# One unit per load: expert weights in six 8 KB slots where three of 16 KB held two units each

## The chip, the cores and the metric

The kernel runs on one core of a Trainium2 chip. The metric is the device time of one execution in microseconds (us), as the median of several runs. The engines are named as the profile names them: PE is TensorE with its matmuls, PEld its weight loads, DVE is VectorE, ACT is ScalarE, POOL is GpSimd, SP is SyncE, which issues most DMAs here. Every engine runs its own instructions in order and waits on semaphores for the others.

## The reference

Four layers run over 96 nodes of 1024 features: an attention layer over a graph, a mixture of eight experts, a graph convolution, and a product in quantized integers. The change lies in the second, which holds most of the weights. Cut to that layer:

```
def _moe_forward(x, centroid, Wg, bg, W1, b1, W2, b2):   # E=8 experts, K=2, D=1024, H=2736
    d2 = sum(x*x) + sum(centroid*centroid) - 2.0 * (x @ centroid.T)
    w, sel = top_k(sqrt(max(d2, 1e-12)), K);  w = softmax(w)
    we = zeros((T, E)).at[arange(T)[:, None], sel].add(w)
    for e in range(E):
        h = silu(xs @ Wg[e] + bg[e]) * (xs @ W1[e] + b1[e])
        out = out + we[:, e:e + 1] * (h @ W2[e] + b2[e])
```

Every expert is computed for all 96 nodes, so all of Wg, W1 and W2 (8 x 3 x 1024 x 2736 numbers of 4 bytes, 269 MB) passes through the core once.

## The kernel before

**Units.** The hidden width of an expert (2736) is cut into three groups (`GROUPS`, line 41) of 1024, 1024 and 688 columns. The work goes in steps t = 0 to 24. Step t computes the gate and up products of one group (`wide`, units j = 0 to 3 from Wg and j = 4 to 7 from W1) and then the down products of the group before it (`down`, j = 8 to 11 from W2). A unit is two blocks of 128 rows, `UNIT` = 2048 numbers (8 KB) in each partition, 1 MB in all; in the narrow group it is 0.69 MB, and the last down units of an expert hold 0.5 and 0.2 MB. Step 0 has only the eight wide units and step 24 only four down units, so there are 8 + 23 x 12 + 4 = 288 units. An expert is three steps: s = 1 (second group), s = 2 (third, narrow group) and s = 3, which is already the first group of the next expert.

**Four stages, one behind the other.** SP loads a piece of raw float32 weights into a slot of `ring`. ACT (`split`, line 723) rounds a unit to a high part `w_hi`. DVE (`split`, line 1061) subtracts it from the raw values and gets the low part `w_lo`. PE (`wide` line 1450, `down` line 1464) multiplies: high by high, high by the low part of x, and low by high, four matmuls of each. `w_hi` and `w_lo` have four buffers (`UNITS`), so ACT may be at most four units ahead of PE: it waits until `s_unit` says that PE is done with unit u - 4.

**The slots.** A load brings two units (2 MB) into one of `RAW` = 3 slots of 16 KB in each partition. ACT waits for the load (`s_full`, line 720) ahead of the even unit of the pair. Load n goes into the slot of load n - 3, and SP waits for `s_lo` (`raw_free`, line 497) until DVE has finished both units of that load.

**What else is queued on the engines in a step.** ACT: `h_high`, `silu_step`, and in s = 2 `bias_high`. DVE: `h_low`, `gated` (h_row, line 1122) between units j = 10 and 11, and in s = 2 also `rhs_maxima` behind j = 5, `rhs_scales` behind j = 9 and `bias_low` (line 1066) behind j = 11. PE begins each step with `add_biases` (line 1435), which at the start of s = 3 waits for that `bias_low`, and turns the h rows of the step before into columns (`to_columns`, line 1473) behind its first unit. POOL, once per expert, reduces the maxima (line 606) and then multiplies, clips, rounds and casts a block of the last layer's weights in `arena` (lines 611 to 618), alongside DVE.

Of the kernel before, what the change touches and what calls it, by code (L numbers as in the profile page):

```python
# [6 lines left out]
def gnn_moe_gcn_int8_kernel(nc, x_in, src_in, dst_in, etype_in, etw_in,  # L7
# [10 lines left out]
    P = 128  # L18
    N, D = x_in.shape
    KD = D // P  # L20
    HALF = D // 2
# [14 lines left out]

    SLOTS, SLOT, RAW = 8, HC * D, 3
    UNIT, UNITS = SLOT // 2, 4  # L40
    GROUPS = [range(0, 8), range(8, 16), range(16, 22)]
    NG = len(GROUPS)
# [2 lines left out]
    def group_width(g):  # L45
        return sum(CW[c] for c in GROUPS[g])
# [6 lines left out]
    def first_unit(t):  # L53

        return 0 if isinstance(t, int) and t == 0 else 12 * t - 4
# [6 lines left out]
    HSLOTS = 4  # L62
# [45 lines left out]
    with ctx:  # L108
# [3 lines left out]
        def sem(name):  # L112
            return ctx.enter_context(nc.semaphore(name))
# [135 lines left out]
        s_gcnb = sem("s_gcnb")  # L249
        s_rblk = sem("s_rblk")  # L250
        s_wt = sem("s_wt")
        s_full = [sem(f"s_full{s}") for s in range(SLOTS)]
        s_piece = [sem(f"s_piece{g}") for g in range(PIECES)]
        s_first = sem("s_first")
        s_t = sem("s_t")
# [113 lines left out]

        rhs_blocks = rhs_in.rearrange("(k p) (b n) -> b p k n", p=P, n=P)  # L370

        RAW_HALVES = {s: half_loaded(LAST[s]) // 16 for s in range(RAW)}

        def load_number(t, i):

            if isinstance(t, int) and t == 0:
                return i
            if isinstance(t, int) and t > LAST_STEP:
                return 6 * t - 6 + i
            return 6 * t - 2 + i  # L380

        def raw_slot(t, i):

            if isinstance(t, int):
                return load_number(t, i) % RAW
            return (1 + i) % RAW

        def raw_loads(e, s, i):

            t = NG * e + s  # L390
            slot = raw_slot(t, i)
            if isinstance(t, int):
                n = load_number(t, i)
                count = n // RAW + 1
                if slot == 0 and n >= RAW:
                    count += (n - 3) // 18
                if t > LAST_STEP and i == 5:
                    count += 1
            else:
                count = 6 * e + (6 * s - 2 + i) // RAW + 1  # L400
                if slot == 0:
                    count = count + e + (6 * s - 5 + i) // 18
            return 16 * (count + RAW_HALVES[slot])
# [7 lines left out]
        def unit_number(t, j):  # L411

            if isinstance(t, int) and t > LAST_STEP:
                return first_unit(t) + j - 8
            return first_unit(t) + j

        def unit_views(t, j, g):


            kind, h = j // 4, j % 2  # L420
            slot = raw_slot(t, j // 2)
            if kind == DOWN:
                n, w = len(down_chunks(g, j - 8)), D
                at = h * len(down_chunks(g, j - 8 - h)) * D
            else:
                n, w = 2, group_width(g)
                at = h * n * w
# [19 lines left out]
        def _(sp):  # L447
# [30 lines left out]
            def load_wide(e, g, a, slot, src):  # L478
                c0, w = GROUPS[g][0] * P, group_width(g)
                sp.dma_start(ring[:, slot, 0:HC * w].rearrange("p (k w) -> p k w", w=w),  # L480
                             src[e, a * HALF:(a + 1) * HALF, c0:c0 + w].rearrange("(k p) w -> p k w", p=P)
                             ).then_inc(s_full[slot], 16)

            def load_down(e, g, b, slot):
                first, last = down_chunks(g, 2 * b)[0], down_chunks(g, 2 * b + 1)[-1]
                w = sum(CW[c] for c in range(first, last + 1))
                whole, row = w // P, e * FF + first * P
                rows = W2.rearrange("e f d -> (e f) d")
                dst = ring[:, slot, :].rearrange("p (c d) -> p c d", d=D)
                sp.dma_start(dst[:, 0:whole, :], rows[bass.ds(row, whole * P), :].rearrange("(c p) d -> p c d", p=P)  # L490
                             ).then_inc(s_full[slot], 16)
                if w % P:
                    sp.dma_start(dst[0:w % P, whole, :], rows[bass.ds(row + whole * P, w % P), :]).then_inc(s_full[slot], 16)

            def raw_free(n):

                sp.wait_ge(s_lo, 2 * n - 2 * RAW + 2)

            def load_step(e, s):

                t, g = NG * e + s, s % NG
                for i in range(2):
                    raw_free(load_number(t, i))
                    load_wide(e, g, i, raw_slot(t, i), Wg[s // NG:NE])
                for i in range(2):
                    raw_free(load_number(t, 2 + i))
                    load_wide(e, g, i, raw_slot(t, 2 + i), W1[s // NG:NE])
                for i in range(2):
                    raw_free(load_number(t, 4 + i))
                    load_down(e, s - 1, i, raw_slot(t, 4 + i))  # L510
                if s == 1:

                    sp.wait_ge(s_rq, 4 * e + 1)
                    sp.dma_start(rblk, rhs_blocks[e]).then_inc(s_rblk, 16)


            half_freed(LAST[0])
            load_wide(0, 0, 0, 0, Wg)
            half_freed(LAST[1])
            load_wide(0, 0, 1, 1, Wg)  # L520
            half_freed(LAST[2])
            load_wide(0, 0, 0, 2, W1)
            raw_free(3)
            load_wide(0, 0, 1, 0, W1)
# [5 lines left out]
            for i in range(2):  # L530
                raw_free(load_number(LAST_STEP + 1, 4 + i))
                load_down(NE - 1, NG - 1, i, raw_slot(LAST_STEP + 1, 4 + i))
# [101 lines left out]
        def _(act):  # L634
# [77 lines left out]
            def split(e, s, j):  # L712

                t, kind = NG * e + s, j // 4
                g = s - 1 if kind == DOWN else s % NG
                if j % 2 == 0:
                    i = j // 2
                    act.wait_ge(s_full[raw_slot(t, i)], raw_loads(e, s, i))
                u = unit_number(t, j)
                if not isinstance(u, int) or u >= UNITS:  # L720
                    act.wait_ge(s_unit, u - UNITS + 1)
                raw, hi, _ = unit_views(t, j, g)
                nc.scalar.copy(hi, raw).then_inc(s_hi, 1)  # L723
# [889 lines left out]
```

## Time and profile before

| | |
|---|---|
| median of 3 runs | 1002.14 us (1002.11 to 1003.67) |
| the profiled execution, its own time | 1004.76 us |
| its span in the trace | 1002.9 us |
| first layer and the start of the second | 0 to about 166 us |
| the expert units on PE (0 to 287) | 166 to 963 us |
| third and fourth layer | 963 to 1003 us |
| HBM read | 308 MB, of which experts 269 MB |
| a load of 2 MB, issue to landing, median | 8.8 to 9.4 us |
| a load of 512 KB of W2, issue to landing, median | 4.3 us |

The profile's page gives the busy share of every engine, the chain of work that ended last, groups of instructions by line with what ended the idle time before them, and the DMAs. The trace answers closer questions: the instructions of one engine in order of time, the waits in total, busy time and DMA rate in a stretch. A line number is one of the kernel before. Where the timeline merges instructions, "x4" is their number and the duration runs from the start of the first to the end of the last; a DMA's row shows its issue, not its transfer.

### The profile page before, as it was taken

To read this page: it belongs to the slowest core of one execution; us is meant where nothing else is said; L and a number is where in the kernel's file an instruction comes from. 1 tells how busy PE (TensorE), PEld (TensorE's weight loads), DVE (VectorE), ACT (ScalarE), POOL (GpSimd) and SP (SyncE) were. 2 spreads that over 40 slices of the span, in tenths; PEclk is the share of its full clock that TensorE was granted. 3 is DMA by queue.
4 is the path that set the end of the run, shared out by engine and by line. 5 is a ranking of instruction groups with operands and counts; after the bars stand their busy time and mean duration, and the time that the engine had idled before them with its cause. 6 is when DMAs were issued, how large, how long until landed. Compare 5 with 4: busy or idle time off the path is not lost.

```text
span 1002.9 us, 12677 instructions
## 1 busy us (share of the span) xinstructions
PE 939.1 (94%) x4746; PEld 692.6 (69%) x4746; DVE 828.2 (83%) x615; ACT 583.2 (58%) x486; POOL 263.6 (26%) x211
## 2 busy tenths in 40 slices
PE   4899998999899999998999999999999998999885
PEld 4899754668567866685668666866677666667653
DVE  4765776878987998899788988998899879988964
ACT  1021264666657766776677757776677657666630
POOL 6720000200700075007000840192029204200510
PEclk9779998899899999998999999999999999999977
DMA  9999985778899998999999989989998989899600
GB/s 258 323 235 212 252 298 201 282 268 324 308 334 354 350 368 319 367 350 333 333 378 349 356 327 344 401 317 367 325 396 305 384 308 377 324 374 359 238 1 16
DMA packets 117529, 308.74 MB, mean 308 GB/s; under 512 B 7900, under 2 KB 44912, under 8 KB 117504
## 3 DMA queue, kind: packets, MB, share of 16 engines
q1 hardware_dynamic: 98656, 293.22, 81.3%
q10 hardware_dynamic: 15360, 14.68, 6.4%
q0 software_dynamic: 3488, 0.50, 0.4%
q8 instruction: 16, 0.26, 0.1%
q14 instruction: 9, 0.07, 0.0%
HBM read 307.98 MB, written 0.39 MB: 307 GB/s over the span
## 4 chain that ended last, share of the span: by engine, by line
PE 33%; DVE 25%; DMA 24%; issue 11%; ACT 6%; ACTq 1%; DVEq 0%; SPq 0%
DMA ring<-in_L_ffn_W_dram 21%; PE bank L1450 18%; DVE w_lo L1061 15%; PE bank L1464 5%; ACT w_hi L723 4%; PE bank L1288 4%; DVE h_row L1122 2%; PE bank L1295 1%; DMA ring<-in_L_gnn_wiv_dram 1%; DMA ring<-in_L_gnn_wk_dram 1%; DVE bias L1066 1%; DVE ring L981 1%; DVE h_lo L1141 1%; PE bank L1424 1%; DMA ring<-in_L_gnn_wq_dram 1%
## 5 line engine op out<-in xcount | busy, mean ns | idle before, releaser
L1061 DVE TENSOR_TENSOR w_lo<-ring,w_hi 128x2048 fp32r<-128x2048 f32 (+2 forms) x288 | 612.4, 2163 | 102.4 <-ACT w_hi L723 102.2
L723 ACT CAST w_hi<-ring 128x2048 fp32r<-128x2048 f32 (+2 forms) x288 | 489.9, 1737 | 252.1 <-DMA ring<-in_L_ffn_W_dram 115.0
L1450 PE MATMUL bank<-w_hi,x_hi 128*96 128x512 f32 (+1 forms) x768 | 196.5, 378 | 0.0
L1450 PE MATMUL bank<-w_lo,x_hi 128*96 128x512 f32 (+1 forms) x768 | 193.9, 375 | 2.2 <-DVE w_lo L1061 2.1
L1450 PE MATMUL bank<-w_hi,x_lo 128*96 128x512 f32 (+1 forms) x768 | 192.9, 373 | 0.0
L1450 PEld LDWEIGHTS bank<-w_lo,x_hi 128*96 128x96 f32 x768 | 123.3, 164 | 43.8 <-DVE w_lo L1061 8.7
L1450 PEld LDWEIGHTS bank<-w_hi,x_lo 128*96 128x96 f32 x768 | 124.6, 164 | 37.4
L1450 PEld LDWEIGHTS bank<-w_hi,x_hi 128*96 128x96 f32 x768 | 120.8, 164 | 38.8 <-issue 4.4
L606 POOL PARTITION_ALL_REDUCE arena<-arena x8 | 17.1, 2134 | 454.1 <-DVE arena L1147 454.1
L1464 PE MATMUL bank<-w_lo,h_hi 128*96 128x512 f32 (+1 forms) x340 | 95.4, 399 | 7.3 <-DVE w_lo L1061 6.7
L611 POOL TENSOR_TENSOR arena<-arena 128x1024 f32<-128x1024 f32 x8 | 76.3, 9543 | 79.4 <-issue 71.5
L1464 PE MATMUL bank<-w_hi,h_hi 128*96 128x512 f32 (+1 forms) x340 | 94.4, 396 | 0.4 <-ACT w_hi L723 0.4
L1464 PE MATMUL bank<-w_hi,h_lo 128*96 128x512 f32 (+1 forms) x340 | 93.6, 394 | 0.0
L1464 PEld LDWEIGHTS bank<-w_lo,h_hi 128*96 128x96 f32 (+1 forms) x340 | 52.8, 161 | 37.8 <-DVE w_lo L1061 17.5
L1464 PEld LDWEIGHTS bank<-w_hi,h_hi 128*96 128x96 f32 (+1 forms) x340 | 53.8, 161 | 25.7 <-issue 2.7
L1464 PEld LDWEIGHTS bank<-w_hi,h_lo 128*96 128x96 f32 (+1 forms) x340 | 54.8, 161 | 24.1
L569 POOL DMA_DIRECT2D bias_raw<-in_L_ffn_bg_dram x48 | 26.0, 547 | 141.0 <-PE bank L1525 139.1
L1288 PE MATMUL bank<-aT,wt 128*128 128x96 f32 x384 | 50.9, 301 | 4.8 <-DVE wt L981 4.2
L679 ACT ACTIVATE arena<-bank,cols 128x96 f32<-128x96 f32 x40 | 10.3, 341 | 75.9 <-PE bank L1288 75.8
L1288 PEld LDWEIGHTS bank<-aT,wt 128*128 128x128 f32 x384 | 50.0, 216 | 5.4 <-DVE wt L981 4.3
L981 DVE STREAM_TRANSPOSE wt<-ring 128x4096 f32<-128x4096 f32 x7 | 31.1, 4441 | 22.6 <-DMA ring<-in_L_gnn_wv_dram 9.7
L616 POOL TENSOR_SCALAR arena<-arena 128x1024 f32<-128x1024 f32 x8 | 42.5, 5316 | 0.7
(213 smaller groups left out, 682.4 us busy)
## 6 DMA issues: line engine op xcount, KB each, us to landing
ring<-in_L_ffn_W_dram SPq DMA_DIRECT2D x72, 2048.0 KB, 9.4
ring<-in_L_ffn_Wg_dram SPq DMA_DIRECT2D x32, 2048.0 KB, 8.8
ring<-in_L_ffn_Wg_dram SPq DMA_DIRECT2D x16, 1376.0 KB, 9.0
ring<-in_L_ffn_W_dram SPq DMA_DIRECT2D x16, 1376.0 KB, 6.8
ring<-in_L_gnn_wo_dram SPq DMA_DIRECT2D x2, 2048.0 KB, 14.4
arena<-in_L_ffn_rhs_dram SPq DMA_DIRECT2D x8, 512.0 KB, 10.8
ring<-in_L_ffn_W_dram SPq DMA_DIRECT2D x8, 512.0 KB, 4.3
ring<-in_L_gnn_wq_dram ACTq DMA_DIRECT2D x16, 128.0 KB, 7.4
```

What stands on the lines that cost most here:

```text
L569: nc.gpsimd.dma_start(rows[:, c0 // 2:c0 // 2 + w], v[e, c0 + i % 2 * w:c0 + (i % 2 + 1) * w].partition_broadcast(2)).then_inc(s_braw, 16)
L606: nc.gpsimd.partition_all_reduce(rinv[:, 1, :], rmax, P, RMAX).then_inc(s_rall, 1)
L611: nc.gpsimd.tensor_tensor(rblk, rblk, rinv[:, 0:1, :].to_broadcast([P, KD, P]), ALU.mult).then_inc(s_rq, 1)
L616: nc.gpsimd.tensor_scalar(rblk, rblk, ROUND, ROUND, ALU.add, ALU.subtract).then_inc(s_rq, 1)
L679: last = nc.scalar.activation(dst[:, k, :], obank[hf][:, c * N:(c + 1) * N], ACT.Identity, bias=cols[:, m * KD + k:m * KD + k + 1])
L723: nc.scalar.copy(hi, raw).then_inc(s_hi, 1)
L981: nc.vector.transpose(dst, src).then_inc(s_wt, 1)
L1061: nc.vector.tensor_tensor(lo, raw, hi.bitcast(F32), ALU.subtract).then_inc(s_lo, 1)
L1122: last = nc.vector.scalar_tensor_tensor(row, up_banks[hb][0:N, 0:w], dist[:, 7, bass.ds(e + s // NG, 1)], row, ALU.mult, ALU.mult)
L1288: last = nc.tensor.matmul(b[:, c * N:(c + 1) * N], w[:, k, col:col + P], src[:, k, :], start=(k == 0), stop=(k == KD - 1))
L1450: last = nc.tensor.matmul((gate_banks, up_banks)[kind][hb][0:N, 0:w], xp[:, k, :], part[:, i, hb * w:(hb + 1) * w], start=False, stop=(par ...
L1464: last = nc.tensor.matmul(acc_bank[hf][0:N, :], hp[rows, at, :], part[rows, i, hf * HALF:(hf + 1) * HALF], start=False, stop=(end and part ...
```

## The change

There are now six slots of 8 KB (`RAW` = 6), in the same bytes of the ring. Each unit has its own load and its own semaphore (`s_raw`), ACT waits ahead of every unit, and SP issues the load of unit u when DVE has finished unit u - 6. The loads of one expert grow from 18 to 36 (the one for the ragged end was split in two before, and is not now), and the bytes are the same. The load of the last layer's block (`rblk`) stands ahead of the last load of step s = 1, where it stood behind it. In the diff the functions that only count landings are left out.

```
-    SLOTS, SLOT, RAW = 8, HC * D, 3
+    SLOTS, SLOT, RAW = 8, HC * D, 6
...
         def unit_views(t, j, g):
-            kind, h = j // 4, j % 2
-            slot = raw_slot(t, j // 2)
+            kind, r = j // 4, raw_slot(t, j)
...
+            slot, at = r // 2, r % 2 * UNIT
...
-            def raw_free(n):
-                sp.wait_ge(s_lo, 2 * n - 2 * RAW + 2)
...
+            def load_unit(e, s, j):
+                t, kind = NG * e + s, j // 4
+                g = s - 1 if kind == DOWN else s % NG
+                raw, r = unit_views(t, j, g)[0], raw_slot(t, j)
+                if kind == DOWN:
+                    chunks_ = down_chunks(g, j - 8)
+                    w = sum(CW[c] for c in chunks_)
+                    part = W2.rearrange("e f d -> (e f) d")[bass.ds(e * FF + chunks_[0] * P, w), :]
+                    if w < P:
+                        raw, src = raw[0:w, 0, :], part
+                    else:
+                        src = part.rearrange("(c p) d -> p c d", p=P)
+                else:
+                    c0, w = GROUPS[g][0] * P, group_width(g)
+                    k0 = 2 * (j % 4) * P
+                    src = (Wg, W1)[kind][s // NG:NE][e, k0:k0 + 2 * P, c0:c0 + w].rearrange("(k p) w -> p k w", p=P)
+                sp.dma_start(raw, src).then_inc(s_raw[r], 16)
             def load_step(e, s):
-                t, g = NG * e + s, s % NG
-                for i in range(2):
-                    raw_free(load_number(t, i))
-                    load_wide(e, g, i, raw_slot(t, i), Wg[s // NG:NE])
...
-                if s == 1:
-                    sp.wait_ge(s_rq, 4 * e + 1)
-                    sp.dma_start(rblk, rhs_blocks[e]).then_inc(s_rblk, 16)
+                for j in range(12):
+                    if s == 1 and j == 11:
+                        sp.wait_ge(s_rq, 4 * e + 1)
+                        sp.dma_start(rblk, rhs_blocks[e]).then_inc(s_rblk, 16)
+                    sp.wait_ge(s_lo, unit_number(NG * e + s, j) - RAW + 1)
+                    load_unit(e, s, j)
...
-                if j % 2 == 0:
-                    i = j // 2
-                    act.wait_ge(s_full[raw_slot(t, i)], raw_loads(e, s, i))
+                act.wait_ge(s_raw[raw_slot(t, j)], raw_loaded(e, s, j))
```

On SP, inside the loop over experts, the part of step s = 1 that loads the first units of W2 and the block for the last layer (`rblk`) reads before (a row "ISA" or "REGISTER_ALU" computes or waits on a count in a register):

```order
L490 ISA [waits s_lo]
L490 DMA ring<-in_L0_ffn_W2_dram 128x4x1024
L497 ISA
L490 ISA [waits s_lo]
L490 DMA ring<-in_L0_ffn_W2_dram 128x4x1024
L513 ISA
L514 ISA [waits s_rq]
L514 DMA arena<-in_L1_ffn_rhs_dram 128x8x128
```

and in the changed kernel:

```order
L475 DMA ring<-in_L0_ffn_W2_dram 128x2x1024
L485 REGISTER_ALU
L475 ISA [waits s_lo]
L475 DMA ring<-in_L0_ffn_W2_dram 128x2x1024
L482 ISA
L483 ISA [waits s_rq]
L483 DMA arena<-in_L1_ffn_rhs_dram 128x8x128
L485 REGISTER_ALU
L475 ISA [waits s_lo]
L475 DMA ring<-in_L0_ffn_W2_dram 128x2x1024
```

Each load is half as large and has a wait for DVE of its own, and the block's load has moved ahead of the step's last one.

On ACT, the first units of the same step (j = 4 to 7) read before:

```order
L721 ISA [waits s_full0]
L723 CAST w_hi0_49<-ring 128x2048 [waits s_unit]
L744 CAST h_hi_59<-bank6 128x384 [waits s_tr]
L744 CAST h_hi_59<-bank7 128x384
L721 REGISTER_ALU
L723 CAST w_hi1_51<-ring 128x2048 [waits s_unit]
L718 ISA
L721 REGISTER_ALU [waits s_full1]
L723 CAST w_hi2_53<-ring 128x2048 [waits s_unit]
L723 CAST w_hi3_55<-ring 128x2048 [waits s_unit]
```

and in the changed kernel:

```order
L689 ISA [waits s_part0]
L691 CAST w_hi0_49<-ring 128x2048 [waits s_unit]
L712 CAST h_hi_59<-bank6 128x384 [waits s_tr]
L712 CAST h_hi_59<-bank7 128x384
L689 REGISTER_ALU [waits s_part1]
L691 CAST w_hi1_51<-ring 128x2048 [waits s_unit]
L689 REGISTER_ALU [waits s_part2]
L691 CAST w_hi2_53<-ring 128x2048 [waits s_unit]
L691 CAST w_hi3_55<-ring 128x2048 [waits s_unit,s_part3]
```

The casts and their order stay; the odd units have a wait for their own load. The order on DVE, PE and POOL is the same in both.

## Rows read from the trace of the kernel before

**Rows 1.** The page: PE's busy time, and the shares of the last-ended chain.

```profile
PE 939.1 (94%) x4746; PEld 692.6 (69%) x4746; DVE 828.2 (83%) x615; ACT 583.2 (58%) x486; POOL 263.6 (26%) x211
PE 33%; DVE 25%; DMA 24%; issue 11%; ACT 6%; ACTq 1%; DVEq 0%; SPq 0%
```

**Rows 2.** The waits (who waited for whom: us in total, times, longest).

```profile
ACT w_hi L723 <- DMA ring<-in_L_ffn_W_dram: 115.0, 71, 3.9
ACT w_hi L723 <- DMA ring<-in_L_ffn_Wg_dram: 80.3, 40, 5.6
```

**Rows 3.** Timeline of PE (start, us): a step's second unit, once or twice per expert.

```profile
202.91 1.13 PE L1450 MATMUL bank<-w_hi,x_hi 128*96 128x512 f32 x4
...
270.66 1.14 PE L1450 MATMUL bank<-w_hi,x_hi 128*96 128x512 f32 x4
...
365.77 1.14 PE L1450 MATMUL bank<-w_hi,x_hi 128*96 128x512 f32 x4
...
468.44 1.17 PE L1450 MATMUL bank<-w_hi,x_hi 128*96 128x512 f32 x4
...
500.44 1.14 PE L1450 MATMUL bank<-w_hi,x_hi 128*96 128x512 f32 x4
...
562.51 1.14 PE L1450 MATMUL bank<-w_hi,x_hi 128*96 128x512 f32 x4
...
658.10 1.14 PE L1450 MATMUL bank<-w_hi,x_hi 128*96 128x512 f32 x4
...
755.57 1.14 PE L1450 MATMUL bank<-w_hi,x_hi 128*96 128x512 f32 x4
...
856.61 1.14 PE L1450 MATMUL bank<-w_hi,x_hi 128*96 128x512 f32 x4
```

**Rows 4.** Timeline of PE, the end of a step s = 2 (idle time, releaser in brackets).

```profile
459.33 1.19 PE L1464 MATMUL bank<-w_lo,h_hi 128*96 128x512 f32 x4 [1.43 <-DVE w_lo L1061]
461.66 0.74 PE L1435 MATMUL bank<-bias,ones_r 2*96 2x512 f32 x4 [1.15 <-DVE bias L1066]
```

**Rows 5.** The chain that ended last (start, us, what) at two such places.

```profile
459.19 2.42 DVE bias L1066
462.41 5.36 PE bank L1450 x12
...
557.19 1.56 DVE bias L1066
559.28 2.96 PE bank L1450 x12
```

**Rows 6.** Timeline of SP's DMA issues: two loads at the start of an expert.

```profile
383.70 5.61 SPq L480 DMA_DIRECT2D ring<-in_L_ffn_Wg_dram  x2
```

**Rows 7.** Timeline of ACT, what became of them.

```profile
392.44 3.71 ACT L723 CAST w_hi<-ring 128x2048 fp32r<-128x2048 f32 x2 [4.81 <-PE bank L1464]
398.83 3.71 ACT L723 CAST w_hi<-ring 128x2048 fp32r<-128x2048 f32 x2 [2.67 <-DMA ring<-in_L_ffn_Wg_dram]
```

**Rows 8.** Timeline of DVE, there and at the end of a step s = 2.

```profile
378.63 4.88 DVE L1061 TENSOR_TENSOR w_lo<-ring,w_hi 128x2048 fp32r<-128x2048 f32 x2 [0.36 <-ACT w_hi L723]
...
394.38 4.49 DVE L1061 TENSOR_TENSOR w_lo<-ring,w_hi 128x2048 fp32r<-128x2048 f32 x2 [2.03 <-ACT w_hi L723]
...
455.73 3.54 DVE L1061 TENSOR_TENSOR w_lo<-ring,w_hi 128x2048 fp32r<-128x2048 f32 x1
```

**Rows 9.** Busy us by stretch: PE, PEld, DVE, ACT, POOL; PE clock, DMA share, GB/s.

```profile
382.00:386.00 4.00, 4.00 (x19) 2.77 (x18) 3.56 (x2) 3.99 (x3) 3.70 (x4) 1.00 0.35 59
441.00:459.00 18.00, 16.70 (x83) 12.66 (x81) 17.16 (x12) 14.51 (x11) 6.42 (x3) 1.00 1.03 412
462.00:468.00 6.00, 6.00 (x19) 3.81 (x16) 6.00 (x3) 2.22 (x3) 5.68 (x2) 0.50 0.76 293
```

**Rows 10.** Timeline of POOL: its multiply in two of the eight experts.

```profile
358.20 14.87 POOL L611 TENSOR_TENSOR arena<-arena 128x1024 f32<-128x1024 f32 x1 [10.31 <-issue]
...
454.43 2.69 POOL L611 TENSOR_TENSOR arena<-arena 128x1024 f32<-128x1024 f32 x1 [9.41 <-issue]
```

More of the change, by code:

```diff
@@ L251, in gnn_moe_gcn_int8_kernel @@
         s_wt = sem("s_wt")
-        s_full = [sem(f"s_full{s}") for s in range(SLOTS)]
+        s_full = [sem(f"s_full{s}") for s in range(HSLOTS)]
+        s_raw = [sem(f"s_part{r}") for r in range(RAW)]
         s_piece = [sem(f"s_piece{g}") for g in range(PIECES)]
@@ L370, in gnn_moe_gcn_int8_kernel, with unit_number, raw_slot, raw_loaded @@
         rhs_blocks = rhs_in.rearrange("(k p) (b n) -> b p k n", p=P, n=P)
[L372 to L377, printed above, removed]
+        def unit_number(t, j):
             if isinstance(t, int) and t > LAST_STEP:
-                return 6 * t - 6 + i
-            return 6 * t - 2 + i
-        def raw_slot(t, i):
+                return first_unit(t) + j - 8
+            return first_unit(t) + j
+        def raw_slot(t, j):
             if isinstance(t, int):
-                return load_number(t, i) % RAW
-            return (1 + i) % RAW
-        def raw_loads(e, s, i):
+                return unit_number(t, j) % RAW
+            return (first_unit(NG) + j) % RAW
+        def raw_loaded(e, s, j):
             t = NG * e + s
-            slot = raw_slot(t, i)
             if isinstance(t, int):
[L393 to L403, printed above, removed]
+                return 16 * (unit_number(t, j) // RAW + 1)
+            assert first_unit(NG) % RAW == first_unit(1) % RAW
+            return 16 * (12 * NG // RAW * e + first_unit(s) // RAW + (first_unit(s) % RAW + j) // RAW + 1)
         def down_chunks(g, q):
@@ L409, in down_chunks @@
             return (GROUPS[g][0:2], GROUPS[g][2:4], GROUPS[g][4:5], GROUPS[g][5:6])[q]
[L411 to L415, printed above, removed]
         def unit_views(t, j, g):
-            kind, h = j // 4, j % 2
-            slot = raw_slot(t, j // 2)
+            kind, r = j // 4, raw_slot(t, j)
             if kind == DOWN:
                 n, w = len(down_chunks(g, j - 8)), D
-                at = h * len(down_chunks(g, j - 8 - h)) * D
             else:
                 n, w = 2, group_width(g)
-                at = h * n * w
+            slot, at = r // 2, r % 2 * UNIT
             cut = lambda v: v.rearrange("p (k w) -> p k w", w=w)
@@ L476, in _ @@
                         sp.dma_start(dst, src).then_inc(s_full[s], 16)
[L478 to L493, printed above, removed]
@@ L495, in raw_free @@
-            def raw_free(n):
-                sp.wait_ge(s_lo, 2 * n - 2 * RAW + 2)
-            def load_step(e, s):
-                t, g = NG * e + s, s % NG
-                for i in range(2):
-                    raw_free(load_number(t, i))
-                    load_wide(e, g, i, raw_slot(t, i), Wg[s // NG:NE])
[L505 to L510, printed above, removed]
-                if s == 1:
-                    sp.wait_ge(s_rq, 4 * e + 1)
-                    sp.dma_start(rblk, rhs_blocks[e]).then_inc(s_rblk, 16)
@@ new lines, in load_step @@
+            def load_step(e, s):
+                for j in range(12):
[4 more added lines that the diff above has]
+                    load_unit(e, s, j)
+            for j in range(8):
+                if j >= RAW:
+                    sp.wait_ge(s_lo, j - RAW + 1)
+                elif j % 2 == 0:
+                    half_freed(LAST[j // 2])
+                load_unit(0, 0, j)
@@ L529, in _ @@
                 load_step(NE - 1, s_)
-            for i in range(2):
-                raw_free(load_number(LAST_STEP + 1, 4 + i))
-                load_down(NE - 1, NG - 1, i, raw_slot(LAST_STEP + 1, 4 + i))
+            for j in range(8, 12):
+                sp.wait_ge(s_lo, unit_number(LAST_STEP + 1, j) - RAW + 1)
+                load_unit(NE - 1, NG, j)
             for hf in range(2):
```

8 lines of the change are left out of this document (removed).

## The prediction

> **What bounds the kernel now.** I read the page first. PE is busy 939 of 1003 us, yet the chain that ended last has PE for only a third and spreads the rest over DVE, the DMAs and issue [rows 1]. So PE is nearly the bound and three stages ahead of it are nearly as slow; the question is how much time PE loses to them. Next the waits: in the expert layer ACT waits 195 us in total for loads of weights [rows 2]. Most of that costs nothing, since ACT is ahead of PE, and the total can't be the gain.
>
> So I measured PE's loss by a clock of its own. Behind the first unit of step s = 3 PE passes the same point of its program once per expert: at 270.66, 365.77, 468.44, 562.51, 658.10, 755.57 and 856.61 us [rows 3]. The differences are 95.11, 102.67, 94.07, 95.59, 97.47 and 101.04 us. The work is the same in each, so the best, 94.07, is what PE needs when it is fed well, and the six together (585.95) lose 585.95 - 6 x 94.07 = 21.5 us. The two steps before the first of these points took 270.66 - 202.91 = 67.75 us, where the same two steps took 562.51 - 500.44 = 62.07 in the best expert [rows 3]: 5.7 us more. Together **27.2 us** can be won in the expert layer by feeding PE better, and nothing else of the program is touched.
>
> Where it is lost: in the expert of 102.67 us PE waits 1.43 us for the last low part of step s = 2 and at once 1.15 us for the bias [rows 4], and the twelve matmuls behind that take 5.36 us where the same twelve take 2.96 in the next expert [rows 5]: behind the pause the granted clock is 0.50, the 1.2 GHz level [rows 9]. That is 5.0 us in all; the experts that end at 270.66 and 856.61 have the same two waits, the first with the clock's drop and the last without. The rest is many waits below 0.7 us.
>
> Why is DVE late there? Follow the ring at the start of an expert. SP issues a load as soon as DVE has finished both units of the load three before. The first load of an expert's second group goes out at 383.70 [rows 6], because DVE ends the second unit of a pair at 378.63 + 4.88 = 383.51 [rows 8]. From 382 to 386 the DMA engines move 59 GB/s where they can move 412 [rows 9]. The load issued at 383.70 is cast from 392.44 on, and the next only from 398.83 on after ACT has waited 2.67 us for it [rows 7]; DVE idles 2.03 us behind the first [rows 8] and some 1.9 behind the second. DVE enters step s = 2, its fullest, without the lead that it could have had.
>
> **The change part by part.**
>
> Earlier issue. With six slots the load of the first of those units no longer waits for the second unit of the old pair. DVE ended the first about 2.2 us earlier, at 381.3 (4.88 us for two units, [rows 8]), so it is issued some 2.3 us earlier than 383.70.
>
> Earlier landing. It also needs only its own 1 MB. At 412 GB/s [rows 9] 2 MB take 5.1 us and 1 MB 2.55 us, so the first unit of every pair lands 2.55 us earlier, even where the DMA engines never stop. The second lands when the pair did. Since ACT and DVE take the units one by one, the low parts of both units can be finished about 2.3 us earlier, a DVE unit being 2.2 us. Here: the first unit is issued at 381.4 and lands near 387, the table's 4.3 us for 512 KB plus 1.3 us for the other half. ACT is then free to start at about 388 instead of 392.44, and the 2.03 us of DVE vanish, as do most of the 2.67 us that ACT waits for the next pair.
>
> Deeper queue. Where DVE works on a unit, five units are landed or on the way, where it was four until the pair was done. What the loads need then fits: an expert's 34.1 MB (33.6 of weights, 0.5 of the last layer) take 83 us at 412 GB/s, against PE's 94.07.
>
> So the lead of DVE on PE builds up in s = 1: a DVE unit takes about 2.2 us and a PE unit 2.8 (12 matmuls; 2.96 with the start, [rows 5]), which over 12 units is some 7 us, less the other work on DVE of about 2.4 us. More than about 6 us it can't be: ACT waits for PE's unit u - 4, from whose end to PE's first need of the low part of u are 3 x 2.8 + 1.9 = 10.3 us, and the cast (3.71 for two, [rows 7]) and DVE's unit take 4.2 of them. The same holds in every expert; I take back the whole 27.2 us and then ask what comes again.
>
> What comes again. (a) POOL's multiply. In three of the seven experts that have a step s = 3 behind them, those with the long pauses, it starts early (9.4 us behind its reduction, [rows 10], none of the three over 9.9), is over in 2.7 to 4.2 us, and POOL's further work runs beside DVE's last unit and bias of s = 2: the unit takes 3.54 us instead of about 2.25 [rows 8] and the bias 2.42 instead of 1.56 [rows 5], together 2.1 us. In the other four it starts over 10 us behind the reduction and drags on for 13 to 18 us ([rows 10], the first line), and DVE is left alone until the next step. No row tells how much of the 2.1 us a longer lead of DVE would hide: between all and nothing. I take nothing, since DVE's bias is already late by half a microsecond in the best expert, and again three experts: 3 x 2.1 = 6.4 us. (b) The clock: behind one such pause it drops again, 5.36 - 2.96 = 2.4 us [rows 5], where now it is two of three. Sum: 8.8 us.
>
> The Trainium skill ("SBUF — State Buffer", section "Who interferes with whom") says that a DVE instruction with two SBUF inputs contends with a GpSimd one that reads SBUF, and that the one that issues first holds the shared ports while the other blocks. The longer DVE unit agrees in kind, though it is lengthened by 1.3 us and not by a whole POOL instruction of 2.69 [rows 10]. By the page (a) would be up to 3 x (2.7 + 0.9) = 10.8 us instead of 6.4, and the time 988.
>
> ACT's extra waits: 144 more register waits of well under 0.1 us each, beside 420 us in which ACT is idle (583 of 1003 busy, [rows 1]): nothing, and at most 0.1 us per unit of lead if ACT were the late one. SP's extra issues: 136 more of about half a microsecond, on an engine that only waits for DVE: nothing. The load of `rblk` ahead of the last unit of s = 1 puts 0.5 MB, 1.3 us at 412 GB/s, before one unit; with five units in the queue that is covered, and without that cover it costs up to 1.3 us per expert. Its wait for POOL's last cast is over long before. The first layer has other loads and keeps its time; the first expert loads land before PE starts at 166 us. At the very end the last four down units hang on DVE's order, not on the loads: 0 to 1 us gained, I take 0.
>
> Sum against the profiled execution: 27.2 - 8.8 = 18.4 us less than 1004.76, or 986.4. The median of the runs was 2.6 us lower, 1002.14, so the same sum gives 983.7, rounded to **984 us**.
>
> **The rivals.**
>
> *POOL everywhere in the short form.* If the new timing lets POOL's multiply in before h_row in all seven experts, 7 x 2.1 = 14.7 us come again, and with three clock drops 7.2 more: 27.2 - 21.9 = 5.3, or 997 us. For it: three of seven do so now, and what parts the two forms is whether POOL starts before DVE's h_row or behind it, less than a microsecond (9.41 against 10.31 us, [rows 10]). Against: POOL's start hangs on its own reduction, while DVE comes to h_row earlier where it no longer waits for loads, which makes the long form likelier.
>
> *The loads are bound by the rate, not by the slots.* From 441 to 459 us the DMA engines run at their full 412 GB/s [rows 9], and PE waits for DVE at 459.33 all the same [rows 4]. If that is the general case and idle stretches such as 382 to 386 are only their rest, each landing stays but for one half load, and the time changes by less than 2 us: 1002.
>
> *A fixed cost per load comes into the open, and the kernel gets slower.* The place is the DMA queue, with 36 loads per expert where 18 stood. A load of 512 KB lands 4.3 us behind its issue, of which 1.3 are its bytes at 412 GB/s; 3.0 us are a fixed part, covered where another load is queued. DMA becomes the bound when 83 us and 36 times the uncovered part pass 97.7, the mean of the six experts: at 0.4 us per load. If a sixth of the fixed part stayed open, 0.5 us, an expert would take 101 us and the kernel 8 x 3.3 = 26 us more: 1029. Against: 412 GB/s over 18 us with three borders of loads inside [rows 9] leave next to nothing per border. No row shows a border between queued loads of 1 MB.
>
> The Trainium skill's page "DMA: Bandwidth & Descriptors", section "Bandwidth", speaks for this rival: it wants at least 1 MiB in a DMA and gives 341 GB/s for a single one of 1 MB. By that an expert's 34.1 MB would take 100 us and the time would be about 1020, an estimate from the page; the row of 412 GB/s is of queued loads of 2 MB and doesn't decide it for 1 MB.
>
> **How the numbers follow.** Forecast 0.72, POOL short everywhere 0.12, bound by the rate 0.08, slower by a cost per load 0.08. The low end: all 27.2 us and 1 us of the tail won, 974. The high end takes in the POOL case: 997. Outside lie the last two cases and a little. A measurement of this kernel can tell about 0.2% (2 us) from no change. Faster by more: 0.72 + 0.12 = 0.84; within 0.2%: 0.08; slower: 0.08.
>
> **What would show it.** In the profile after, the points of rows 3 should lie 94 to 96 us apart in every expert. The waits of ACT for loads should fall from 195 us to below 60, no 4 us stretch of step s = 3 should show the DMA engines near 59 GB/s, and loads of 1 MB should still come at about 410 GB/s where they queue. The first unit of an expert should be cast about 4 us earlier against PE. POOL's multiply should be long in at least four of seven. I am wrong if the points keep their distances though ACT's waits shrink (then DVE or POOL is what PE waits for), or if the rate with queued 1 MB loads is below 380 GB/s.

## The result and the profile after

| | before | after |
|---|---|---|
| median of 4 runs | 1002.90 us (1002.11 to 1003.67) | 969.79 us (965.45 to 973.00) |
| profiled execution, its own time | 1004.76 us | 965.45 us |
| its span | 1002.9 us | 963.7 us |

The ratio is 0.9675, with a 95% interval of 0.9629 to 0.9722: 33 us faster. The forecast was 984 us, so the direction was right and the gain was 1.75 times the 19 us forecast; the time lies below the range, whose low end was 974.

The first view is the page of the kernel after: busy times, the PE clock in tenths by slice, and the shares of the last-ended chain. It answers to [rows 1].

```profile
PE 922.4 (96%) x4746; PEld 690.8 (72%) x4746; DVE 815.6 (85%) x615; ACT 589.5 (61%) x486; POOL 386.7 (40%) x211
...
PEclk9789998999999999999999999999999999999977
...
PE 85%; DVE 8%; DMA 3%; ACT 2%; issue 2%; ACTq 0%; SPq 0%; DVEq 0%
```

PE now holds 85% of the chain, where it held 33%. POOL is busy 123 us longer with the same 211 instructions. That looks like a loss; the experiments show that it costs nothing.

The waits (us in total, times, longest) answer to [rows 2].

```profile
ACT w_hi L691 <- PE bank L1418: 131.8, 143, 6.5
...
ACT w_hi L691 <- PE bank L1432: 77.8, 68, 1.7
DVE w_lo L1029 <- ACT w_hi L691: 75.2, 86, 4.9
```

ACT used to wait 195.3 us for the loads of W and Wg. Of that 2.2 us are left (the list of groups by line gives them), and ACT waits 209.6 us for PE instead (131.8 + 77.8, in 211 of its 288 casts): it is four units ahead and stops because PE has not freed a buffer.

PE's point of [rows 3], once per expert, in the timeline of PE (start, us):

```profile
198.59 1.14 PE L1418 MATMUL bank<-w_hi,x_hi 128*96 128x512 f32 x4
...
260.24 1.14 PE L1418 MATMUL bank<-w_hi,x_hi 128*96 128x512 f32 x4
...
353.89 1.14 PE L1418 MATMUL bank<-w_hi,x_hi 128*96 128x512 f32 x4
...
447.54 1.14 PE L1418 MATMUL bank<-w_hi,x_hi 128*96 128x512 f32 x4
...
822.15 1.14 PE L1418 MATMUL bank<-w_hi,x_hi 128*96 128x512 f32 x4
```

The first distance is 61.65 us where it was 67.75. The other six are 93.65 us each, to a hundredth, where they were 94.07 to 102.67. From the first of these points to the second unit of the last step, PE took 705.08 us where it took 735.22: 30.1 us. The part behind that took 60.07 us where it took 64.82: 4.7 us. The first point came 4.3 us earlier in this pair of profiles, and 1.2 us later than before in a second profile of the same kernel (experiment e1). The first expert product starts at 166.36 us before, at 164.01 after and at 169.19 in e1; the work ahead of it is the same in all. From there to the first point the units already go through the new slots, and PE took 34.6 us after and 34.9 in e1, where it took 36.6 before.

Three more views of the kernel after. First the busy times by stretch (columns as in [rows 9]): the whole expert layer; 366 to 378, which is where PE stands as it stood about 378 to 390 before; and the stretch of the lowest rate in this expert.

```profile
206.00:915.00 709.00, 707.89 (x3446) 524.06 (x3445) 646.12 (x404) 511.13 (x373) 329.01 (x110) 1.00 0.97 358
...
366.00:378.00 12.00, 12.00 (x53) 8.36 (x52) 10.55 (x7) 6.87 (x5) 11.82 (x3) 1.00 0.99 352
...
374.00:378.00 4.00, 4.00 (x19) 2.76 (x18) 2.84 (x3) 2.27 (x2) 3.82 (x3) 1.00 1.02 417
408.00:412.00 4.00, 4.00 (x19) 2.81 (x18) 4.00 (x3) 2.19 (x2) 0.00 (x0) 1.00 0.77 235
```

PE idles 1.1 of 709 us. The granted clock is 1.00, the 2.4 GHz level, throughout. From 206 to 900 us PE is busy 694.00 us of 694, where it was busy 679.00 before: these 15 us of idle time are only about half of the 30.1 us that the distances show. Part of the rest is the clock, granted at 0.57 on average over the 8 us from 263 and again from 461 in the kernel before; while it is low PE counts as busy. The stretch of 59 GB/s has no counterpart: the lowest 4 us of this expert move 235 GB/s, and PE is busy in all of them. Loads of 1 MB that queue come at 417 GB/s.

Then POOL's multiply and DVE beside it (start, us, idle time with releaser), which answer to [rows 10, 8, 5]:

```profile
345.46 30.30 POOL L581 TENSOR_TENSOR arena<-arena 128x1024 f32<-128x1024 f32 x1 [10.46 <-issue]
```

```profile
344.79 1.05 DVE L1090 SCALAR_TENSOR_TENSOR h_row<-bank,dist,h_row 96x344 f32<-96x344 f32 x2
345.76 2.28 DVE L1029 TENSOR_TENSOR w_lo<-ring,w_hi 128x2048 fp32r<-128x2048 f32 x1
347.96 1.64 DVE L1034 SCALAR_TENSOR_TENSOR bias<-bias_raw,odd,bias 128x1368 fp32r<-128x1368 f32 x1
```

The multiply is long in all seven experts with a step s = 3 behind them, 29.3 to 30.5 us; each starts 0.49 to 1.65 us behind the start of h_row. The last unit takes 2.28 us and the bias 1.64, as if POOL were not there.

### The profile page after: what moved, and what is told of

It reads as the page before. It is cut to its first block, busy times and chain, and to the rows that moved or that the text cites. A ratio compares the mean times of both kernels' runs of the same rounds, so it can differ in the third digit from the quotient of the medians.

```text
span 963.7 us, 13060 instructions
## 1 busy us (share of the span) xinstructions
PE 922.4 (96%) x4746; PEld 690.8 (72%) x4746; DVE 815.6 (85%) x615; ACT 589.5 (61%) x486; POOL 386.7 (40%) x211
## 4 chain that ended last, share of the span: by engine, by line
PE 85%; DVE 8%; DMA 3%; ACT 2%; issue 2%; ACTq 0%; SPq 0%; DVEq 0%
PE bank L1418 48%; PE bank L1432 24%; PE bank L1256 4%; DVE w_lo L1029 2%; PE bank L1441 1%; PE bank L1263 1%; DMA ring<-in_L_gnn_wk_dram 1%; PE bank L1392 1%; DMA ring<-in_L_gnn_wiv_dram 1%; PE bank L1403 1%; DVE ring L949 1%; PE bank L1549 1%; DMA ring<-in_L_gnn_wq_dram 1%; ACTq L627 0%; DVE wt L949 0%
## 5 line engine op out<-in xcount | busy, mean ns | idle before, releaser
L1029 DVE TENSOR_TENSOR w_lo<-ring,w_hi 128x2048 fp32r<-128x2048 f32 (+2 forms) x288 | 600.6, 2119 | 76.0 <-ACT w_hi L691 75.2
L691 ACT CAST w_hi<-ring 128x2048 fp32r<-128x2048 f32 (+2 forms) x288 | 496.1, 1741 | 211.7 <-PE bank L1418 131.8
L581 POOL TENSOR_TENSOR arena<-arena 128x1024 f32<-128x1024 f32 x8 | 220.3, 27542 | 86.7 <-issue 86.7
L1418 PE MATMUL bank<-w_hi,x_hi 128*96 128x512 f32 (+1 forms) x768 | 193.9, 374 | 0.0
L1418 PE MATMUL bank<-w_hi,x_lo 128*96 128x512 f32 (+1 forms) x768 | 190.9, 371 | 0.0
L1418 PE MATMUL bank<-w_lo,x_hi 128*96 128x512 f32 (+1 forms) x768 | 190.2, 370 | 0.0
L949 DVE STREAM_TRANSPOSE ring<-ring 128x4096 f32<-128x4096 f32 x6 | 26.7, 4443 | 11.4 <-DMA ring<-in_L_gnn_wik_dram 6.0
```

Of the source, the lines that this page charges most:

```text
L581: nc.gpsimd.tensor_tensor(rblk, rblk, rinv[:, 0:1, :].to_broadcast([P, KD, P]), ALU.mult).then_inc(s_rq, 1)
L949: nc.vector.transpose(dst, src).then_inc(s_wt, 1)
L1029: nc.vector.tensor_tensor(lo, raw, hi.bitcast(F32), ALU.subtract).then_inc(s_lo, 1)
L1418: last = nc.tensor.matmul((gate_banks, up_banks)[kind][hb][0:N, 0:w], xp[:, k, :], part[:, i, hb * w:(hb + 1) * w], start=False, stop=(par ...
```

## The experiments

Each distance below is one of [rows 3]: the first pair, then the six experts. "The loop" is from the first of these points to the second unit of the last step (735.22 us before, 705.08 after), and "the tail" what follows (64.82 and 60.07). Each kernel was timed beside runs of the kernel before on the same chip, whose medians were 1003.05 (e1 to e4), 1001.35 (e5 to e8) and about 1004.7 (e9 to e12). Of the kernel before there is one profile; its runs on the four chips lie between 994 and 1010 us.

**e1: the kernel after once more**, with no edit.

> The changed kernel once more, unaltered, for the spread of its runs (965 to 973 us so far) and for a second profile. If the spread comes from the first layer, the points of PE behind the first unit of step s = 3 lie 93.65 us apart here too, and the time up to the first expert unit differs. If it comes from the expert layer, some of these distances are longer than 94 us. I expect the first.

969.66 us, ratio 0.9668 (0.9629 to 0.9707). The loop is 705.06 us, again with six distances of 93.65. The first point is at 204.10 where it was at 198.59. So these two profiles differ ahead of the expert layer and in the tail (58.60 us against 60.07), while the distances of a well-fed kernel can be compared to a tenth of a microsecond.

**e2: earlier landing alone.** The load of an even unit is issued only when both units of the old pair are done, as before the change; ACT still waits for each unit's own load.

```
-                    sp.wait_ge(s_lo, unit_number(NG * e + s, j) - RAW + 1)
+                    sp.wait_ge(s_lo, unit_number(NG * e + s, j) - RAW + 2 - j % 2)
```

> The changed kernel, but the load of an even unit is issued only when both units of the old pair are done, as before; each unit still lands and is waited for by itself. It separates earlier landing from earlier issue. If landing of 1 MB by itself is what matters (a lead of DVE 2.5 us longer), the time stays near 970 us and PE's distances at 93.65 us. If the deeper queue is what matters, half or more of the 33 us come back: 985 us or more. I expect 972 us.

975.03 us, ratio 0.9738 (0.9698 to 0.9778): 28 of the 33 us. The loop is 707.36. Six of its seven distances are as in the kernel after; one is 95.95, and in exactly that expert POOL's multiply was short (2.9 us, the others 16.8 to 26.5).

**e3: earlier issue alone.** ACT waits for the loads of both units ahead of the even one; SP issues as in the kernel after.

```
+                if j % 2 == 0:
+                    act.wait_ge(s_raw[raw_slot(t, j + 1)], raw_loaded(e, s, j + 1))
```

> The changed kernel, but ScalarE waits for both loads of a pair ahead of its even unit; loads are still issued unit by unit. It leaves only the earlier issue. By the theory that each part wins something on its own: 975 to 990 us. If earlier landing is all: about 1000 us. If the deeper queue is all: 970 us.

979.87 us, ratio 0.9781 (0.9738 to 0.9823): 23 us. The loop is 715.12, with distances of 61.64, 96.11, 95.94, 93.66, 95.95, 96.67 and 93.64. Here POOL's rows are the ones to see; these are three of its eight multiplies, one for each of the first three distances:

```profile
257.50 20.10 POOL L581 TENSOR_TENSOR arena<-arena 128x1024 f32<-128x1024 f32 x1 [10.70 <-issue]
349.14 3.63 POOL L581 TENSOR_TENSOR arena<-arena 128x1024 f32<-128x1024 f32 x1 [8.69 <-DVE arena L1125]
446.16 2.54 POOL L581 TENSOR_TENSOR arena<-arena 128x1024 f32<-128x1024 f32 x1 [9.61 <-issue]
```

All seven agree: 20.1, 3.6, 2.5, 19.6, 2.7, 2.5 and 25.1 us long. Where the multiply is short the distance is 2.3 to 3.0 us above 93.65, and where it is long it is 93.65. The short one at 349.14 starts 1.26 us ahead of h_row (350.40), the long one of the fourth expert (543.70) 1.41 us behind it (542.29).

**e4: the kernel before with almost no work on POOL.** Multiply, clip and round run on one of the eight row blocks, and the other seven stay unscaled. The diff shows the multiply; clip and round change likewise.

```
-                nc.gpsimd.tensor_tensor(rblk, rblk, rinv[:, 0:1, :].to_broadcast([P, KD, P]),
+                nc.gpsimd.tensor_tensor(rblk[:, 0:1, :], rblk[:, 0:1, :], rinv[:, 0:1, :],
```

> The kernel before, in which GpSimd multiplies, clips and rounds only one of the eight row blocks of the last layer's weights (the other seven go into the last product unscaled), so that GpSimd has some 20 us less to do per expert. The rival says that PE's long pauses come from GpSimd's multiply beside DVE's last unit and bias of step s = 2, and that the loads matter little: then this kernel comes near the changed one, 975 us or less. By the theory of the slots the pauses of 2.6 us and the clock's drops mostly go (some 8 to 12 us), but the waits for loads stay: 988 to 995 us.

983.92 us, ratio 0.9817 (0.9777 to 0.9858): 19 us faster. The loop is 716.12 and no distance passes 96.96; the tail keeps 64.63. The time lies between the two that were named, 975 for the rival and 988 to 995 for the theory of the slots: in the kernel before, POOL's work has a share of its own in the loss.

**e5: the same on the kernel after.**

> The changed kernel with GpSimd's multiply, clip and round on one of eight row blocks only (seven go into the last product unscaled). If PE is fed without a gap already, the expert layer stays as it is, 93.65 us per expert, and only the last step and the tail may win 0 to 2 us: 968 to 970 us. If GpSimd's share of the ports still costs PE something, 965 us or less.

970.56 us, ratio 0.9693 (0.9653 to 0.9733), within 0.2% of the kernel after. The loop is 705.08. Busy times by stretch:

```profile
206.00:900.00 694.00, 694.00 (x3372) 513.05 (x3371) 619.19 (x393) 499.86 (x363) 270.56 (x108) 1.00 0.98 361
```

PE is busy 694.00 of 694.00 us, as in the kernel after: 93.65 us is the floor of this program. So the part of POOL's work that e4 and e5 take away, seven eighths of multiply, clip and round, costs 19 us in the kernel before and nothing in the kernel after. POOL does not come free by it: the multiply of the one block that is left still lasts 27.8 to 28.9 us in five of the seven experts, and 0.6 and 0.8 us in the two where it starts ahead of h_row.

**e6: the kernel after with the maxima one unit earlier** (behind j = 4, ahead of `h_low`), which pushes POOL's multiply ahead of DVE's h_row.

```
                 split(e, s, 4)
+                if s == 2:
+                    rhs_maxima(e)
                 h_low(t - 1, s - 1, h_hi, h_lo)
```

> The changed kernel with VectorE's maxima of the last layer's block (step s = 2) behind unit j = 4 instead of j = 5, ahead of h_low. GpSimd's reduction, and 10 us behind it its multiply, then start about 2.5 us earlier, ahead of VectorE's h_row, which stays where it is. If what decides is whether the multiply starts before h_row, it takes the short form (under 5 us) in all experts, the last unit of s = 2 and the bias are lengthened, and an expert takes 95.9 instead of 93.65 us: 7 x 2.3 = 16 us more, 986 us. If the form is set by VectorE's idle time alone, nothing changes: 970 us.

991.24 us, ratio 0.9904 (0.9863 to 0.9945): 21.5 us slower than the kernel after. POOL and DVE in the timeline:

```profile
350.19 4.46 POOL L581 TENSOR_TENSOR arena<-arena 128x1024 f32<-128x1024 f32 x1 [11.47 <-DVE arena L1123]
```

```profile
352.29 1.05 DVE L1090 SCALAR_TENSOR_TENSOR h_row<-bank,dist,h_row 96x344 f32<-96x344 f32 x2
353.26 3.53 DVE L1029 TENSOR_TENSOR w_lo<-ring,w_hi 128x2048 fp32r<-128x2048 f32 x1
356.72 2.41 DVE L1034 SCALAR_TENSOR_TENSOR bias<-bias_raw,odd,bias 128x1368 fp32r<-128x1368 f32 x1
359.05 3.12 DVE L1029 TENSOR_TENSOR w_lo<-ring,w_hi 128x2048 fp32r<-128x2048 f32 x1
```

All eight multiplies are short, 4.4 to 4.5 us. Every distance is 2.3 to 3.0 us above the floor, and the first 2.4; the loop is 722.01, 16.9 us more. The tail is 64.55, 4.5 us more, and there it is three units of DVE that run beside POOL:

```profile
928.50 9.61 DVE L1029 TENSOR_TENSOR w_lo<-ring,w_hi 128x2048 fp32r<-128x2048 f32 x3
```

In the kernel after the same three take 6.68 us.

**e7: the kernel before with the maxima one unit later** (behind j = 6).

```
-                    if s == 2 and j == 5:
+                    if s == 2 and j == 6:
```

> The kernel before with the maxima behind unit j = 6 instead of j = 5, so that GpSimd's multiply comes about 1.6 us later, behind h_row. If its early start makes the long pauses, these vanish in the three experts that have them, some 3 x 5 us, and the distances of PE's points lie between 94 and 98 us: 985 to 992 us. If the loads alone make the pauses, it stays at 1003 us.

1001.77 us, ratio 1.0011 (0.9970 to 1.0052): no change. All multiplies ahead of the last are long (13.3 to 16.7 us), and the two long pauses of [rows 4] are gone, but the distances are 96.65 to 97.83 in all experts. The distances are as expected, and the time is not: 985 to 992 us was wrong. In this profile the loop is 730.73 us, 4.5 less than before, and the tail 66.30, 1.5 more. That a pause also gives the loads time to catch up, so that without it the same time is lost in small waits, would explain it, but no run shows it by itself. Nor does this run keep POOL off DVE; it only moves the multiply. In the groups by line (busy us, mean ns of one), DVE's full-sized units before, here and in e4 are

```profile
L1061 DVE TENSOR_TENSOR w_lo<-ring,w_hi 128x2048 fp32r<-128x2048 f32 x208 | 493.3, 2407 | 87.3 <-ACT w_hi L723 87.1
...
L1061 DVE TENSOR_TENSOR w_lo<-ring,w_hi 128x2048 fp32r<-128x2048 f32 x208 | 491.3, 2398 | 88.8 <-ACT w_hi L723 88.8
...
L1061 DVE TENSOR_TENSOR w_lo<-ring,w_hi 128x2048 fp32r<-128x2048 f32 x208 | 471.8, 2301 | 90.7 <-ACT w_hi L723 90.7
```

so POOL's work lengthens them by some 20 us in all, here as before, and e4 alone takes that away. In the kernel after they take 476.2 us, and 468.1 in e5. In e2 they take 492.7, as before, and the kernel is fast all the same: what the slower DVE costs depends on whether the loads leave it a lead.

**e8: four slots of 1 MB**, the depth that the kernel before had while it worked on a pair (two small tiles of the first layer moved to another slot).

```
-    SLOTS, SLOT, RAW = 8, HC * D, 6
+    SLOTS, SLOT, RAW = 8, HC * D, 4
```

> The changed kernel with four slots of 1 MB instead of six, two thirds of the bytes that the kernel before had. A slot is taken for about 4.3 us of ScalarE and VectorE work plus 5.5 to 7 us from issue to landing, so four slots bring a unit every 2.5 to 2.9 us against the 2.6 that PE needs on average. If unit-sized slots are what matters, it is still near or below the kernel before: 985 to 1010 us. If the depth in bytes matters most, it is far slower, 1050 us or more. I expect 1000 us.

1037.86 us, ratio 1.0368 (1.0305 to 1.0431). I expected about 1000; the depth was worth far more than that. ACT waits again for what it waited for before:

```profile
ACT w_hi L691 <- DMA ring<-in_L_ffn_W_dram: 150.0, 130, 3.2
...
ACT w_hi L691 <- DMA ring<-in_L_ffn_Wg_dram: 90.3, 75, 3.5
```

**e9: both brakes at once**, the waits of e2 and e3 together. That is the kernel before in its timing, but with 36 loads per expert.

> The changed kernel with both brakes: the even unit's load is issued only when both units of the old pair are done, and ScalarE waits for both loads of a pair. What is left of the change is that 1 MB goes per load, with 36 loads per expert for 18. If a load has no cost of its own in a queue, this is the kernel before: 1000 to 1005 us. If a border between loads costs 0.1 us or more, DMA-bound stretches lengthen and it is slower than 1005 us. I expect 1003 us.

1009.54 us, ratio 1.0056 (1.0027 to 1.0084). The gain is gone entirely, and 5 us more. Were all 5 us the price of the 136 additional loads (288 for 152), one would cost 0.04 us. But POOL's multiply is short in five of the seven experts here and in three in the profile before; at the 2.3 us that e3 shows for one, two more are an estimated 4.6 us. So a cost of a load is not shown here.

**e10: twice as many loads again.** Each unit comes in two loads of 512 KB, 72 per expert.

```
-                sp.dma_start(raw, src).then_inc(s_raw[r], 16)
+                    sp.dma_start(raw[:, 0:HALF], src[:, 0:HALF]).then_inc(s_raw[r], 16)
+                    sp.dma_start(raw[:, HALF:D], src[:, HALF:D]).then_inc(s_raw[r], 16)
```

> The changed kernel with every unit loaded by two DMAs of half its bytes (512 KB), 72 loads per expert; slots, waits and order stay. By the rival of a fixed cost per load this is where it shows: 3.0 us are the fixed part of a lone load, and 0.3 us of it uncovered in each of the 72 would take 83 + 22 = 105 us per expert and 1060 us in all. If queued loads hide it, 970 us. I expect 970 us, at most 975.

970.94 us, ratio 0.9684 (0.9643 to 0.9725), all six distances 93.65 or 93.66. A cost per load stays covered down to 512 KB, and queued loads of that size come nearly as fast as larger ones. From 379 to 397 us (columns as in [rows 9]):

```profile
379.00:397.00 18.00, 18.00 (x85) 12.15 (x84) 16.42 (x11) 12.97 (x10) 16.13 (x16) 1.00 1.02 404
```

**e11: the load of `rblk` back behind the last unit of s = 1.**

> The changed kernel with the load of the last layer's block behind the last load of step s = 1, where it stood before, instead of ahead of it. If that move does nothing, since PE is never short of a unit, 970 us and 93.65 us per expert. If it had a share in the gain, some distances are longer and the time is 972 us or more.

971.46 us, ratio 0.9674 (0.9627 to 0.9722), loop 705.03: this part of the change does nothing.

**e12: the kernel after with the maxima one unit later.**

> The changed kernel with the maxima behind unit j = 6 instead of j = 5, so that GpSimd's multiply starts some 2 us later, well behind VectorE's h_row. The multiply takes the long form in all experts as in the changed kernel, and VectorE has 2 us less room between the maxima and the scales. If its lead covers that, 93.65 us per expert and 970 us, and this is the same time with a wider margin against the short form. If not, 94 to 95 us per expert, 972 to 980 us.

970.05 us, ratio 0.9649 (0.9607 to 0.9692), loop 705.04. The same time, with more distance from the loss of e6: the seven multiplies start 1.09 to 2.45 us behind h_row, where the kernel after has 0.49 to 1.65 and its second profile (e1) 0.11 to 1.45.

## Why the prediction was right in kind and too small in size

**What bounds the kernel, and why.** Right in the main. The loads held ACT, ACT held DVE, and DVE held PE; POOL's work, which lengthens DVE's units, had a share that the prediction saw only at the end of step s = 2 (e4). The unit named in the prediction, cast from 392.44 on when PE's point was at 365.77, thus 26.67 us behind it, shows it best. Its row in the timeline of ACT after is

```profile
376.37 1.91 ACT L691 CAST w_hi<-ring 128x2048 fp32r<-128x2048 f32 x1 [1.73 <-PE bank L1432]
```

which is 22.48 us behind PE's point at 353.89: 4.2 us earlier, where "about 4" was forecast, and now released by PE.

**Earlier issue and earlier landing.** Both are real, and they are not additive. e3 wins 23 us with the one, e2 28 us with the other, both together 33, neither nothing (e9). Each was costed at about 2.3 us per pair, and either alone nearly suffices, because PE takes no more once it is fed. In the loop e3 is 10.0 us and e2 2.3 us above the kernel after, and all of it lies in the four and the one expert with a short multiply; in the others PE is at its floor. So that landing brought more than issue is not shown: the two differ by how often the multiply fell ahead of h_row.

**The winnable time: 27.2 us forecast, 30.1 measured.** I took the best expert of before, 94.07 us, as what PE needs. It was not quite undisturbed: the floor is 93.65. Over seven distances that is 7 x 0.42 = 2.9 us, the whole difference.

**"What comes again": 8.8 us forecast, 0 measured. This is the step that failed.** Its price was good: 2.1 us per expert with a short multiply, and e2, e3 and e6 measure 2.3 to 3.0. Its reason held too: of the 84 multiplies in the experts of twelve profiles (all but e4 and e5) the short ones start ahead of h_row and the long ones behind it, but for two, short though 0.02 us (e9) and 3.79 us (e8) behind. What was wrong was the count: I let three of seven experts keep the short form, and none did. The argument was in the text, under the rival, where it says that DVE comes to h_row earlier when it no longer waits for loads "which makes the long form likelier"; I did not carry it into the sum. With no short multiply there is no pause and no clock drop, so the 2.4 us of the clock went with it. The condition should have been worked out from DVE's own timetable rather than counted in a kernel where the loads disturb it. The margin is small: 0.49 us in the kernel after, 0.11 in e1, 0.40 in e10 and 0.29 in e11, though all 28 multiplies of these four are long. e6 shows the price of missing it, 21.5 us; the rival "POOL everywhere in the short form" was the right mechanism with a full price larger than the 14.7 us given to it.

**Whether a longer lead of DVE hides that cost**, which was left open between all and nothing: nearly nothing. e6 has a steady supply of weights and still pays 2.3 us and more per expert, because the bias for s = 3 is made at the end of DVE's fullest step and PE waits for it at once.

**The tail: 0 forecast, 4.7 us measured.** "Hang on DVE's order, not on the loads" was wrong. In the timeline of PE before, the waits there are these (idle time and releaser in brackets):

```profile
942.16 0.71 PE L1473 MATMUL bank<-ident,h_row 96*128 96x96 f32 x6 [1.09 <-DVE h_row L1122]
...
952.55 1.53 PE L1464 MATMUL bank<-w_hi,x_hi 128*96 128x512 f32 x4 [3.87 <-DVE x_lo L1141]
```

After, the two are 0.31 and 0.80 us. I read 3.87 as DVE's order, but this is DVE before, in its last two units ahead of `x_lo`:

```profile
944.79 6.98 DVE L1061 TENSOR_TENSOR w_lo<-ring,w_hi 128x2048 fp32r<-128x2048 f32 x2 [0.49 <-ACT w_hi L723]
```

They took 6.98 us beside POOL's multiply and clip, where two such units alone take 4.49 ([rows 8], 394.38), and DVE had waited for ACT ahead of them. The clock adds to it: behind the 3.87 us it is granted at 0.66 on average from 952 to 957, and twelve matmuls take 4.42 us (952.55 to 956.97) where they take 2.85 after (914.25 to 917.10). Two causes are there, and each suffices: without POOL's work the tail keeps its length (e4, 64.63, with waits of 2.63 and 2.58 us at the same two places), and with good loads but a short multiply it does too (e6, 64.55). Either half of the change alone brings the tail down (e2 59.37, e3 58.71). The tail of the kernel after is itself 60.07 in one profile and 58.60 in the other, so its gain is 4.7 to 6.2 us.

**The sum again.** The forecast took 18.4 us off. The 8.8 that did not come again, the 2.9 of the floor and the 4.7 of the tail make it 34.8: 1002.9 - 34.8 = 968.1 us against the measured 969.8. The start of the first expert product, which differs by 5.2 us between two profiles of the same kernel, covers the rest. The low end of the range was built from 27.2 + 1 us. It should have had the 34.8.

**The signs named in advance.** The points lie 93.65 us apart, just below the 94 to 96 forecast; ACT's waits for loads are 2.2 us, below the 60; queued loads of 1 MB come at 417 GB/s over 4 us and at 408 over 18 (374 to 392), and the multiply is long in seven of seven, where at least four were asked for.

**The rivals.** "Bound by the rate" fell: ACT's waits for loads are gone, at a mean rate of 358 GB/s in the layer, well below what queued loads reach. "A fixed cost per load" fell by e10. The page "DMA: Bandwidth & Descriptors" of the Trainium skill (section "Bandwidth") asks for at least 1 MiB in a DMA; here the measurement differs for loads that queue: 512 KB each came at 404 GB/s over 18 us (e10), against 412 with 2 MB, and gave 970.9 us against 969.8 with loads of 1 MB.

**POOL beside DVE.** "SBUF — State Buffer" in the Trainium skill (section "Who interferes with whom") says that the first to issue blocks the other. The traces agree, in direction and in size. In e6 POOL's multiply lasts from 350.19 to 354.65, and its first half passes under the DVE unit that ends at 352.38. DVE's next unit starts at 353.26, 1.39 us ahead of the multiply's end, and takes 1.25 us more than 2.28. In e8, at 360.21, a unit starts as a multiply gets its turn and takes 4.50 us: 2.2 more, about the 2.4 us that a multiply takes where nothing holds it up. So the prediction's 1.3 us, which it set against a whole POOL instruction, was the rest of one, and the page's rule is not contradicted. In the long form POOL is the one held up: 30 us, across more than fifteen instructions of DVE, whose next gap is the 0.29 us at 373.8. Why POOL gets a turn between some instructions of DVE and not between others stays open.

## What to carry to other kernels

When an engine repeats the same work, take the distances between one of its points per repetition: they give the floor and the loss directly, where total waits (195 us here) say little. A ring that is freed and filled in the unit in which it is consumed gains at issue and at landing, but here the two together brought little more than the larger. Keep the bytes in flight: four slots of 1 MB were worse than three of 2 MB. Where a loss depends on which of two instructions starts first, work out that order anew for the changed timing and price both outcomes in full, as what was counted in the old kernel does not carry over. Then look at the margin in more than one profile.

## What the runs showed of the hardware that I had not expected

- The same multiply on POOL (128 x 1024 values) took 2.4 to 4.5 us when it started ahead of DVE's h_row, 9 to 31 us behind it, in 82 of 84 cases. The 30 us appear where DVE hardly idles; the kernel before, whose DVE had more gaps, shows 13 to 18. One eighth of the values took just as long there (11 to 14 us in e4, 28 in e5).
- POOL busy 387 us instead of 264, with the same instructions, cost nothing. A busy share of POOL beside a full DVE can be mostly waiting.
- Dividing a transfer further cost nothing visible: over 18 us, 412 GB/s with queued loads of 2 MB, 408 with 1 MB and 404 with 512 KB, and 0.04 us at most for each load more in e9.
